# A GRU scan beside an expert FFN: the order of the state copy and the low half on GpSimd, and of z and 1-z on ScalarE

**Trace summary.** How to read it: one execution, slowest core, us unless ns; L and a number is a source line. 1 busy time by engine, 2 the same in 40 slices (tenths; PEclk the granted TensorE clock), 3 DMA queues, 4 the chain that set the end, 5 groups by cost and what they waited for, 6 DMA issues and landing times.

```text
span 3006.8 us, 158572 instructions
## 1 busy us (share of the span) xinstructions
PE 2679.4 (89%) x69122; PEld 1975.4 (66%) x69122; DVE 2183.7 (73%) x7136; ACT 1056.4 (35%) x3485; POOL 1231.2 (41%) x2955
## 2 busy tenths in 40 slices
PE   5599898987899899899989998998999899899999
PEld 2344343433555677777777777777777777777788
DVE  4667666571566788888888888888888888888832
ACT  3452636261122233333333333333333333333333
POOL 0441312021222355455545544544555455455544
PEclk9599999998899999999999999999999999999999
DMA  4102010102210224323332432243243224322244
GB/s 168 60 2 47 3 33 13 26 20 56 41 14 4 62 81 89 89 80 85 88 88 80 93 83 84 83 91 86 83 92 88 80 81 91 88 82 83 81 140 134
DMA packets 271431, 215.83 MB, mean 72 GB/s; under 512 B 162576, under 2 KB 214032, under 8 KB 270352
## 3 DMA queue, kind: packets, MB, share of 16 engines
q1 hardware_dynamic: 269584, 201.49, 25.5%
q10 hardware_dynamic: 1152, 4.19, 0.3%
HBM read 188.85 MB, written 16.78 MB: 68 GB/s over the span
## 4 chain that ended last, share of the span: by engine, by line
PE 38%; DVE 27%; issue 5%; ACT 3%; POOL 1%; DMA 1%; DVEq 0%; SPq 0%; POOLq 0%; ACTq 0%
PE ps L1034 25%; PE ps L1056 7%; DVE h L945 6%; DVE turn_n L930 4%; DVE turn L933 4%; PE ps L1069 4%; DVE npre L936 4%; ACT cand L841 3%; DVE fresh L942 3%; DVE hcur L944 3%; DVE hcur L947 2%; PE ps L1045 1%; DMA gi<-gi_scratch 0%; POOL hid L779 0%; DMA w<-in_w 0%
## 5 line engine op out<-in xcount | busy, mean ns | idle before, releaser
L1034 PE MATMUL ps<-whh,hcur 128*32 128x128 f16 x49152 | 790.7, 221 | 168.7 <-DVE hcur L947 143.5
L1034 PEld LDWEIGHTS ps<-whh,hcur 128*32 128x32 f16 x49152 | 699.2, 97 | 319.1 <-DVE hcur L947 285.4
L1056 PE MATMUL ps<-hb,w 128*128 128x256 f16 x6400 | 812.6, 274 | 2.5 <-issue 2.0
L1056 PEld LDWEIGHTS ps<-hb,w 128*128 128x128 bf16 x6400 | 605.8, 98 | 103.4 <-issue 6.2
L834 ACT ACTIVATE r<-ur 128x16 f32<-128x16 f32 x512 | 110.6, 216 | 1007.3 <-DVE ur L924 1007.3
L1069 PE MATMUL ps<-hid,w 128*128 128x256 f16 x3200 | 435.4, 273 | 14.9 <-POOL hid L779 14.9
L779 POOL TENSOR_TENSOR hid<-hidf,hid 128x256 f16<-128x256 f32 x400 | 268.6, 671 | 346.6 <-ACT hid L830 346.6
L767 POOL TENSOR_TENSOR hidf<-up 128x256 f32<-128x256 f32 x400 | 292.9, 732 | 169.1 <-DVE up L915 151.6
L1069 PEld LDWEIGHTS ps<-hid,w 128*128 128x128 bf16 x3200 | 298.5, 98 | 69.4 <-issue 18.7
L759 POOL COPY hb<-hcur 128x32 f16<-128x32 f16 x512 | 170.5, 333 | 320.6 <-DVE hcur L947 320.6
L921 DVE STREAM_TRANSPOSE turn<-ps 128x128 f32<-128x128 f32 x512 | 162.3, 317 | 172.9 <-PE ps L1034 161.3
(11 more groups left out here) (139 smaller groups left out, 3333.7 us busy)
## 6 DMA issues: line engine op xcount, KB each, us to landing
w<-in_w SPq DMA_DIRECT2D x400, 256.0 KB, 2.7
w<-in_w SPq DMA_DIRECT2D x400, 128.0 KB, 2.4
gi_scratch<-stage SPq DMA_DIRECT2D x48, 256.0 KB, 2.6
gi<-gi_scratch SPq DMA_DIRECT2D x16, 768.0 KB, 9.4
x2T<-in_xT SPq DMA_DIRECT2D x4, 1024.0 KB, 7.6
out<-xo ACTq DMA_DIRECT2D x8, 512.0 KB, 3.1
stage<-in_W_hh SPq DMA_DIRECT2D x1, 3072.0 KB, 10.9
x2T<-in_W_ih SPq DMA_DIRECT2D x1, 3072.0 KB, 11.8
```

Source lines behind the costliest of these rows:

```text
L1034: mm = pe.matmul(ps[j * COLS:(j + 1) * COLS, bank, 0:P], hcur[:, k], whh[:, s, k, at:at + P], start=(k + s == 0), stop=(k == KT - 1 and s ...
L1056: mm = pe.matmul(ps[:, UB[u], w * TOK:(w + 1) * TOK], w13[:, u, w, k], hb[:, f % 2, s, k].rearrange("p b t -> p (b t)"), start=(w + k + s ...
```

**Old kernel.**

- median of 3 executions: 3007.75 us (3006.93 to 3011.0)
- the profiled execution: 3008.64 us
- its span in the profile: 3006.8 us
- busy: TensorE / VectorE / GpSimd / ScalarE: 2679.4 / 2183.7 / 1231.2 / 1056.4 us
- chain of waits: TensorE / VectorE / ScalarE / GpSimd: 38% / 27% / 3% / 1% of the span
- scan step alone (first block), stretch read 765 to 985 us: TensorE busy 204.34 of 220 us
- scan with FFN, stretch read 1010 to 2856 us: TensorE busy 1692.15 of 1846 us
- FFN alone, stretch read 2860 to 3006 us: TensorE busy 139.63 of 146 us

**Task.**

```python
def cell(h, x):
    gi = x @ W_ih + b_ih
    gh = h @ W_hh + b_hh
    i_r, i_z, i_n = jnp.split(gi, 3, axis=-1)
    h_r, h_z, h_n = jnp.split(gh, 3, axis=-1)
    r = jax.nn.sigmoid(i_r + h_r)
    z = jax.nn.sigmoid(i_z + h_z)
    n = jnp.tanh(i_n + r * h_n)
    h_new = (1.0 - z) * n + z * h
    return (h_new, h_new)
...
def _mlp(x, w1, w2, w3):
    a = jnp.dot(x, w1.T).astype(jnp.float32)
    b = jnp.dot(x, w3.T).astype(jnp.float32)
    h = (jax.nn.silu(a) * b).astype(x.dtype)
    return jnp.dot(h, w2.T)
...
x = x + ffn(gru(cond_2048, x))
```

**Patch.** On GpSimd, the copy of the new state comes ahead of the low half of the chunk before. On ScalarE, z comes ahead of 1-z; VectorE's product z·h waits for z alone, and it waits for 1-z ahead of the product that uses it.

```diff
@@ GpSimd, in the loop over steps
                         gates(blk + 1, 0)
+                    copy_states(blk, i)
                     if f >= 0 and i > 0:
                         for c in gate_at[i - 1]:
                             low_half(f, c)
                     if f >= 1 and i == 0:
                         for c in gate_at[TB - 1]:
                             low_half(f - 1, c)
-                    copy_states(blk, i)
                     if f >= 0:
                         for c in gate_at[i]:
                             products(f, c)
@@ ScalarE, early
                 act.wait_ge(uz_ready, g + 1)
+                nc.scalar.activation(z[:], uz[:], ACT.Sigmoid).then_inc(z_ready, 1)
                 nc.scalar.activation(omz[:], uz[:], ACT.Sigmoid, scale=-1.0).then_inc(z_ready, 1)
-                nc.scalar.activation(z[:], uz[:], ACT.Sigmoid).then_inc(z_ready, 1)
@@ VectorE, late
                 dve.wait_ge(copied, g + CREDIT)
-                dve.wait_ge(z_ready, 2 * g + 2)
+                dve.wait_ge(z_ready, 2 * g + 1)
                 nc.vector.tensor_tensor(zh[:], z[:], h[:], ALU.mult).then_inc(kept, 1)
                 dve.wait_ge(kept, g + 1)
+                dve.wait_ge(z_ready, 2 * g + 2)
                 dve.wait_ge(cand_ready, g + 1)
                 nc.vector.tensor_tensor(fresh[:], cand[:], omz[:], ALU.mult).then_inc(fresh_done, 1)
```

**After the run.** Faster: a run takes 2.9% less time than it did.

The kernel after takes 2922.88 us (median of 4 executions, 2920.03 to 2925.19) beside 3009.38 us for the kernel before (the three executions of the table ahead and a fourth): a ratio of 0.9712, 95% interval 0.9695 to 0.9729, or 86.5 us less. I had predicted 2913 us, range 2885 to 2955. The execution behind the profile has a span of 2923.3 us.

What follows compares the result with a forecast made beforehand. In the scan-with-FFN stretch a loop of TensorE's scan matmuls and VectorE's gate arithmetic sets the end; 0.35 to 0.4 us saved in some 250 waits, about 95 us, gives 2913 us, range 2885 to 2955.

Steps and rivals of the forecast that it cites:

- The main cause: Scan with FFN: VectorE's h stalls behind GpSimd's low half inside the loop, mean 534 ns against 0.17 us without a chunk.
- The bound: Scan with FFN: a stalled step never gains more than TensorE idled there waiting for hcur; ceiling 120 us.
- the 161 us of stalls: Scan with FFN: h's extra length over 445 steps, about 0.36 us each.
- 95 us in some 250 of 274 waits: Scan with FFN: total gain expected from TensorE's waits for hcur, 0.35 to 0.4 us each.
- The place: Low half behind the state copy, beside VectorE's product out of PSUM and transposes: no new stall, product stays 0.41 us.
- The price of a later z: Gap before hidf, about 0.43 us, filled by the 0.67 us low half: hidf and z come 0.24 us later.
- The step on the swap: ScalarE, z ahead of 1-z: z first returns about 0.1 us, but 1-z then delays tanh by about 0.1 us.

**Why the prediction was right, and where its terms were off.**

**The main cause was right.** I had said that VectorE's write of the new state `h` stalls behind GpSimd's low half inside the loop that sets the end, and that moving the low half behind the state copy ends this. The runs show it. `h` took 534 ns on average in the stretch where scan and FFN share TensorE and 169 ns after. With the GpSimd move alone the kernel took 2914.3 us against 3007.8 us. With the low half replaced, in its old place, by writes of about the same length, it took 2907.7 us and `h` 168 ns. The main cause of the 86.5 us is thus a clash of two operations that both read SBUF at the same moment, not the order or the load of GpSimd. The length of `h` had shown it ahead of any run: in the step read there, the low half ended at 2002.78 us and `h` at 2002.81 us, though `h` handles 16 elements a partition and the low half 256. In the Trainium skill, "SBUF — State Buffer", section "Who interferes with whom", this is a lock: whichever operation begins first has the shared pair for its whole length and the other waits. In the step read, `h` indeed ends 0.03 us behind the low half, and not before it.

**The bound was right.** I took the gain not from the 161 us of stalls but from TensorE's idle time for hcur, 120.0 us. That wait fell to 23.0 us, 97 us less, where I had counted 95 us in some 250 of 274 waits; by this reckoning some 64 us of the stalls had been covered by FFN matmuls. The 22 to 24 waits that remain last up to 2.6 us each and are nearly the same in every variant with a short `h`, so they have another cause. In the kernel after, 20 us of the 23 stand in six groups of three (about 0.7, 0.2 and 2.5 us), one group in each block, in the few steps in which VectorE also chooses the experts for a block; in the block read, the longest stands right behind that work.

**That 95 met 97 is in part luck.** The sum took 0.1 us off the gain of each stalled step for a later z, which the runs don't show (see below). In the timeline of the kernel before, 258 of the 274 waits are below 0.6 us, most of them near 0.28 or near 0.50 us. With at most 0.5 us taken from each they give 97 us, with at most 0.4 us, as the sum had it, 86 us. The rounding to 0.35 to 0.4 us in 250 waits hid the difference.

**The place was right.** I expected no new stall where the low half went, because VectorE there multiplies out of PSUM and transposes. Beside it `up1` took 415 ns before and after, and the transpose of r 317 ns.

**The price of a later z was wrong.** I had charged 0.1 us a stalled step, since the low half in front of `hidf` would make `hidf`, and z behind it, 0.24 us later. The first half came true: by the timelines up to 2700 us, `hidf` begins 0.14 us behind the end of `up1` before the change and 0.38 us after it (medians). The second did not. GpSimd's sum for z needs a transpose of VectorE, and it begins 0.08 us behind the end of that transpose in both kernels (medians; the means are 0.083 and 0.101 us). In most steps after the change GpSimd still waited for that transpose (192.5 us in 259 waits). With the low half cut to a sixteenth, TensorE's wait for hcur stayed at 21.9 us against 23.0 us. The delay of `hidf` is thus nearly all absorbed before z.

**The step on the swap failed.** I had said that z first returns 0.1 us and that 1-z then delays the tanh by as much. Both activations stood ahead of the tanh already, so the swap delays nothing there. It returns nothing either: `fresh`, the product of the tanh and 1-z, stands behind `zh`, the product z·h, in VectorE's order, and it needs the tanh (`cand`) too. `zh` and the tanh ended within 0.02 us of each other before, so an earlier `zh` leaves VectorE waiting for the tanh. Alone, the swap cost about 6 us (ratio 1.0019, 1.0009 to 1.0029). A part of it can be read in the steps. Before (end of the tanh 2001.74, `fresh` at 2001.84):

```profile
2001.52 0.22 ACT L841 ACTIVATE cand<-npre 128x16 f32<-128x16 f32 x1
2001.54 0.18 DVE L939 TENSOR_TENSOR zh<-z,h 128x16 f32<-128x16 f32 x1
...
2001.84 0.17 DVE L942 TENSOR_TENSOR fresh<-cand,omz 128x16 f32<-128x16 f32 x1
```

After, first VectorE's timeline and then ScalarE's (end of the tanh 2005.01, `fresh` at 2005.14):

```profile
2004.72 0.17 DVE L939 TENSOR_TENSOR zh<-z,h 128x16 f32<-128x16 f32 x1
2005.14 0.18 DVE L943 TENSOR_TENSOR fresh<-cand,omz 128x16 f32<-128x16 f32 x1 [0.24 <-ACT cand L841]
```

```profile
2004.79 0.22 ACT L841 ACTIVATE cand<-npre 128x16 f32<-128x16 f32 x1
```

`zh` ends early, VectorE stands idle until the tanh is done, and `fresh` begins 0.13 us behind the tanh instead of 0.10 us. It is so throughout: by the timelines from 1010 to 2700 us this gap is 0.109 us on average in the kernel before and 0.118 us with the GpSimd move alone, but 0.134 us with the swap alone and 0.132 us in the kernel after (over 400 steps each). In the first block, where the scan runs alone, it reaches TensorE: from 760 to 960 us the wait for hcur was 17.0 us in 53 waits before and 18.7 us in 54 with the swap alone. In the stretch with the FFN little of it does, 122.1 us with the swap alone against 120.0 us before: in the stalled steps `h` begins later but still ends with the low half, and is the shorter for it (median 647 ns against 668 ns). Together that places some 4 us of the 6; the rest, and why an idle VectorE begins later behind the tanh, stay open.

**Why 86.5 and not 95.** The wait for hcur gave 97 us. Given back were 9.7 us of down matmuls waiting for the later low half (11.0 to 20.7 us) and 8.4 us ahead of the scan matmuls with no releaser in the profile (5.4 to 13.8 us); I had counted neither. TensorE was also busy 4.4 us less in the stretch (1692.15 to 1687.78 us). Together that is 83.3 us, beside 83.5 us between the spans of the two profiled executions (3006.8 and 2923.3 us). The swap's cost, where there is one, lies inside these figures and can't be added to them.

**What to carry to other kernels.**

When a small VectorE operation has two very different lengths, look at what GpSimd does in the same moment, and whether both end together; here the stall stood in the row as busy time and not as a wait. Move the off-path GpSimd operation to where VectorE reads an input from PSUM, as it did here without a stall, and take the gain from the idle time of the engine that sets the end, not from the stall. Check a second edit that rides along by itself: here the swap of z and 1-z showed no gain, and alone it made the kernel about 6 us slower.

**What the runs showed of the hardware.**

A GpSimd write of constants beside `h` left it at 0.17 us, where a two-input subtraction of about the same length made it 0.67 us. Beside a VectorE product with one input from PSUM the same subtraction left that product at 0.41 us. VectorE's busy time in the page thus held waiting: it fell from 2183.7 to 1995.9 us, 188 us, with the same instructions at work. I had expected the stalls of `h`, 161 us of it; a few other operations, `hcur` and `fresh` among them, had shown lengths of up to 0.70 us before and show none above 0.18 us after.
